# A macaron layer on one core: ScalarE's queue reordered around the turned z and y rows, and VectorE's pairs set behind the x searches

**Profile.** One profiled execution on the slowest core, in us unless ns is written; L12 is line 12 of the kernel. 1 busy time (PEld: TensorE's weight loads), 2 busy tenths in 40 slices (PEclk: granted clock), 3 DMA queues, 4 the chain that ended last, 5 costly groups with the idle time before them and its releaser, 6 DMA issues. The chain is left out here.

```text
span 1603.8 us, 53439 instructions
## 1 busy us (share of the span) xinstructions
PE 1505.8 (94%) x20960; PEld 1335.3 (83%) x20960; DVE 1519.2 (95%) x5932; ACT 1146.2 (71%) x3028; POOL 572.4 (36%) x423
## 2 busy tenths in 40 slices
PE   2999999999999999999999899999999999999998
PEld 1788888988889878888888888789878988778897
DVE  5999899999999999999999999999999999999994
ACT  5578878876887778677768777787778665556642
POOL 3222245433343532364225433333532354221222
PEclk8999999999999999999999999999999999999999
DMA  5111101111101111011110111101111011110011
GB/s 183 28 29 28 28 5 26 29 28 28 28 3 29 28 35 28 3 35 28 35 28 2 35 29 35 28 2 35 28 35 35 3 35 35 35 35 20 22 33 38
DMA packets 26155, 48.51 MB, mean 30 GB/s; under 512 B 4529, under 2 KB 5681, under 8 KB 25777
## 3 DMA queue, kind: packets, MB, share of 16 engines
q1 hardware_dynamic: 25904, 45.11, 10.9%
HBM read 7.34 MB, written 4.19 MB: 7 GB/s over the span
## 5 line engine op out<-in xcount | busy, mean ns | idle before, releaser
L548 PE MATMUL acc<-upw,sg 128*128 128x128 f32 x4096 | 485.3, 277 | 0.0
L548 PEld LDWEIGHTS acc<-upw,sg 128*128 128x128 f32 x4096 | 470.6, 192 | 2.6
L507 PE MATMUL stream<-xs,down 128*128 128x128 f16 x2048 | 362.2, 223 | 35.2 <-ACT flipped L737 20.6
L630 ACT ACTIVATE sg<-stream 128x512 f32<-128x512 f32 x512 | 302.6, 597 | 96.1 <-PE stream L509 72.5
L508 PE MATMUL stream<-xs,down 128*128 128x128 f16 x2048 | 361.9, 223 | 0.0
L509 PE MATMUL stream<-xs,down 128*128 128x128 f16 x2048 | 361.7, 223 | 0.0
L966 POOL TENSOR_TENSOR x_all<-x_all,x_t 128x512 f32<-128x512 f32 x32 | 40.7, 1273 | 739.0 <-DVE hot_b L1174 725.1
L535 PEld LDWEIGHTS gate<-vbd,hot_b 128*128 128x128 f16 x8192 | 256.9, 98 | 51.3 <-DMA vbd<-vw 37.2
L1174 DVE TENSOR_TENSOR hot_b<-iota_b,b 128x4096 f16<-128x4096 f16 x128 | 297.6, 2348 | 0.0
L535 PE MATMUL gate<-vbd,hot_b 128*128 128x64 f16 x8192 | 265.7, 194 | 27.9 <-DMA vbd<-vw 18.8
L1182 DVE TENSOR_TENSOR sg<-sg,gate 128x1024 f32<-128x1024 f32 x192 | 232.0, 1216 | 40.0 <-PE gate L535 40.0
(11 more groups left out here) (143 smaller groups left out, 2824.9 us busy)
## 6 DMA issues: line engine op xcount, KB each, us to landing
vbd<-vw SPq DMA_DIRECT2D x128, 192.0 KB, 3.6
vbd<-vw SPq DMA_DIRECT2D x128, 64.0 KB, 2.0
out<-x_all SPq DMA_DIRECT2D x16, 256.0 KB, 2.1
x_all<-x SPq DMA_DIRECT2D x1, 3584.0 KB, 12.5
sg<-down_t SPq DMA_DIRECT2D x1, 1024.0 KB, 7.4
x_all<-x SPq DMA_DIRECT2D x1, 512.0 KB, 3.9
sg<-w_gu_t SPq DMA_DIRECT2D x1, 256.0 KB, 5.3
w_qkv<-w_qkv_t SPq DMA_DIRECT2D x1, 192.0 KB, 3.6
```

Of the source, the lines that this page charges most:

```text
L507: pe.matmul(o, down[:, 0, e], xs[:, odd, 0, tok], start=True, stop=False)
L548: pe.matmul(acc[:, t, :], sg[:, t % 2, a, :], upw[:, a, :], start=(a == 0), stop=False)
L630: act.activation(sg[:, t % 2, 4 * j:4 * j + 4, :].rearrange("p a t -> p (a t)"), bank(f"down {t}", m, j), ACT.Silu).then_inc(dn_out, 1)
```

**Timings so far.**

| | before |
|---|---|
| median of 3 runs, us | 1608.11 (1603.97 to 1608.97) |
| profiled execution, us (span) | 1605.9 (1603.8) |
| TensorE matmul busy | 1505.8 us, 94% |
| VectorE busy | 1519.2 us, 95% |
| ScalarE busy | 1146.2 us, 71% |
| GpSimd busy | 572.4 us, 36% |
| mean granted TensorE clock | 0.983 of full speed |

**Reference program.**

```python
x = x + 0.5 * ffn(layernorm(x))
x = x + attn(layernorm(x))
x = x + 0.5 * ffn(layernorm(x))

def ffn(z):                       # 2048 experts, 4 heads, 8 of 128 x 128 key pairs
    q = (z @ w_queries.T).reshape(b, t, 2, h, n)
    sim = einsum('btphn,hkpn->pbthk', q, keys)
    sx, ix = top_k(sim[0], 8);  sy, iy = top_k(sim[1], 8)
    scores, pos = top_k((sx[..., :, None] + sy[..., None, :]).reshape(..., 64), 8)
    indices = take((ix[..., :, None] * 128 + iy[..., None, :]).reshape(..., 64), pos)
    ew = silu(einsum('btd,bthkd->bthk', z, down_embed[indices])) * softmax(scores)
    experts = einsum('bthk,bthkd->btd', ew, up_embed[indices])
    return (silu(z @ w_gate.T) * (z @ w_up.T)) @ w_down.T + experts

def attn(x):
    q, k, v = split(rms_norm(x) @ w_qkv.T)
    w = exp(rms_norm(k));  y = cumsum(w * v) / (cumsum(w) + 1e-6)
    u, g = split((sigmoid(rms_norm(q)) * y) @ w_swiglu.T)
    return x + (u * silu(g)) @ w_out.T
```

**Change tried.** Seven moves, with no arithmetic added or taken away. On ScalarE: `take_y` goes ahead of `take_residual`; the gain rows (x scaled in place for attention's residual) leave `mix_rows` and go to the next slot, as do the squares of q and k (`mean_squares`); adding one to exp(-q) leaves `exponentials` and goes to the next slot; the copy of tile 2's lent gate stands between attention's sums and its squares. On GpSimd, attention's inverse roots wait until VectorE has written the pairs of the next slot. On VectorE, the pairs follow the last tile's x searches.

```diff
-            def mix_statistics(m):
+            def mix_sums(m):
                 act.wait_ge(res_d, order.index((0, m)) + 1)
                 wait(act, r12_d, 2 * m)
                 wait(act, shift_d, m)
                 for t in range(TPB):
                     act.activation(scaled[:, t, :], x_all[:, m * TPB + t, :], ACT.Identity, scale=-1.0 / P,
                                    accum_out=mix_centre[:, t:t + 1]).then_inc(mcentre_d, 1)
+
+            def mix_squares(m):
                 for t in range(TPB):
                     act.wait_ge(mcentre_d, TPB * m + t + 1)
                     act.activation(unused[:, t, :], scaled[:, t, :], ACT.Square, scale=-1.0 * P,
...
                 for t in range(TPB):
                     act.activation(z_buf[:, t, :], x_all[:, m * TPB + t, :], ACT.Identity, scale=r12[:, 1, t:t + 1],
                                    bias=shift_12[:, 1, t:t + 1]).then_inc(z_d, 1)
+
+            def gain_rows(m):
+                act.wait_ge(r12_d, 2 * m + 2)
+                act.wait_ge(shift_d, m + 1)
+                act.wait_ge(z_d, TPB * m + TPB)
                 for t in range(TPB):
                     xv = x_all[:, m * TPB + t, :]
                     act.activation(xv, xv, ACT.Identity, scale=gain_x[:, t:t + 1],
...
                     act.activation(e_q, e_q, ACT.Exp, scale=rqk[:, t:t + 1]).then_inc(eq_d, 1)
+
+            def finish_queries(m):
+                buf = m % 4
                 act.wait_ge(eq_d, 5 * m + 4)
                 act.activation(flat(q_exp[:, buf]), flat(q_exp[:, buf]), ACT.Copy, bias=1.0).then_inc(eq_d, 1)
...
+                for m in mixed(n, 4):
+                    take_y(m)
                 if n >= 1:
                     take_residual(n - 1)
-                for m in mixed(n, 4):
-                    take_y(m)
                 if nxt:
                     take_sims(n + 1, 2)
                 if cur:
                     take_down(n, 1)
                 for m in mixed(n, 4):
                     take_gate(m)
+                for m in mixed(n, 2):
+                    finish_queries(m)
+                for m in mixed(n, 1):
+                    mean_squares(m)
+                    gain_rows(m)
                 if cur:
                     lend_gate(n, 1)
...
                 for m in mixed(n, 0):
-                    mix_statistics(m)
+                    mix_sums(m)
                 if cur:
                     lend_gate(n, 2)
+                for m in mixed(n, 0):
+                    mix_squares(m)
                 if second and n > -2:
                     normalise(n + 2)
...
                 for m in mixed(n, 0):
                     take_qkv(m)
-                for m in mixed(n, 0):
-                    mean_squares(m)
...
                     weigh_lent(n, 2)
+                if nxt:
+                    pool.wait_ge(tail_d, at(n + 1, "pairs_b"))
                 for m in mixed(n, 0):
                     mix_scales(m)
...
                 if nxt:
+                    best_there(n + 1, 3)
+                    where_x(n + 1, 3)
                     pairs(n + 1)
-                    where_x(n + 1, 3)
                     for h in range(H):
                         where_y(n + 1, 3, h)
```

**Estimate beforehand.** TensorE and VectorE were taken to bound the kernel together; from gains of 28 and 30 us that do not simply add it took 24 us, plus 1 us outside: 1608 - 25 = 1583 us, range 1567 to 1601.

**After the run.**

| | before | after |
|---|---|---|
| median of 4 runs, us | 1607.82 | 1561.66 (1561.25 to 1562.43) |
| profiled execution, us (span) | 1605.9 (1603.8) | 1562.4 (1560.7) |
| TensorE matmul busy, us | 1505.8 | 1491.1 |
| TensorE idle in the span, us | 98.0 | 69.6 |
| VectorE busy, us | 1519.2 | 1494.7 |

Idle is the span less the busy time. Either engine accounts for the 43.1 us of the span: TensorE 28.4 us of idle and 14.7 us of busy time, VectorE 18.6 us of idle and 24.5 us of busy time.

The account below looks back on a forecast made before the run.

Parts of the forecast that it names:

- Where the time goes: Whole kernel: TensorE and VectorE bound it together, each waiting for the other once per slot.
- TensorE's term: Between 100 and 1240 us: about 28 of TensorE's 34.2 us behind ScalarE's z and y copies go, capping the stretch.
- VectorE's wait term: Between 100 and 1240 us: VectorE's 24.6 us behind the gate matmuls shrink by about 18 us.
- VectorE's pairs: First pair sum, 100 to 1240 us: at half or more of 23, 1.44 us mostly goes, 12 of 17 us.
- The sum: TensorE's 28 us and VectorE's 30 us do not simply add: 24 us, as some waits return, and 1 us outside.
- The strongest way to the other side: ScalarE's moved work delays the copy of tile 1's lent gate; 1 us in 16 slots without gain makes 1624 us.

**Why the direction was right and the size wrong.**

**The main cause.** The kernel gained 46 us mostly because ScalarE copies the transposed (turned) z and y rows out of PSUM in time, so that TensorE no longer stops before the experts and no longer falls to half clock at those stops. With ScalarE's z and y moves alone the kernel took 1572.7 us, 33 us less than the kernel before beside it (1605.3 us). Taken out of the whole change singly, the z part (gain rows and add-one moved to the next slot) cost 26 us, the y part (y ahead of the residual, squares of q and k moved) some 12 us and the earlier copy of tile 2's gate 7 us.

**Where the time goes: right.** The prediction said that TensorE and VectorE bound the kernel together and that the gain of each is capped by the other. Moving the pairs alone freed 23.3 us of VectorE's work and gave 9 us, since 13.4 us came back as waits; VectorE then stood before ScalarE's copies and the gates. Only that each waits for the other once per slot is too much: between 100 and 1240 us of the kernel before, with 23 pair sums, VectorE waited 15 times for the gates, and TensorE 4 times for VectorE's products.

**TensorE's term: the step that failed.** The prediction put TensorE's gain at 28 us, all of it idle time behind ScalarE's copies, and took that as the cap of the whole stretch; half clock behind the stops was put at nothing, without a reason. TensorE's idle time fell by 28.4 us over the span (98.0 to 69.6), but its matmul time also fell, by 14.7 us with the same instructions. The nine spells at a granted clock of 0.50, the lower of its two levels (1.2 against 2.4 GHz), are gone between 100 and 1500 us, and the profile's mean clock gives 13 us for the whole run. So the cap was 43 us, not 28. The price of one spell was measured with the z part put back: the slot takes 49.7 us without a stall, 51.6 us with a 2.5 us stall and 53.1 us with stall and spell. The rows that would have shown it were in the trace of before: the granted clock is 0.54 over the 2.7 us that follow the 2.33 us stop. The Trainium skill, TensorE: Matmul & The Clock Gate, Part 1: The HAM clock gate, lists two states of this clock, 1.2 and 2.4 GHz; the granted 0.50 and 1.00 agree.

That the idle time came out so near to the 28 us is partly luck. The waits for the two copies fell by 32.2 us (34.2 to 2.0) between 100 and 1240 us of before, and 6.5 us came back behind VectorE's products (4.0 to 10.5). The prediction had waits return at the weight DMA; there TensorE's fell, from 18.8 to 16.0 us over the whole run.

**VectorE's wait term: right.** Between 100 and 1240 us the wait for the gates was to shrink by about 18 us, as the gates come late by the same stall; it fell from 24.6 to 6.7 us. With ScalarE's z and y moves alone it fell from 40.0 to 14.9 us over the whole run, and with the pair moves alone it stayed at 40.8 us, which bears the reason out.

**VectorE's pairs: right in kind, sized at less than half.** The prediction gave 12 us to the first pair sum (VectorE's sum of the best x and y scores), expecting it to be freed at half of the 23 slots between 100 and 1240 us. In these slots it fell from 34.8 to 10.3 us: 13 slots in which it had taken 1.86 us or more gave 21.0 us of that, the other ten 3.5 us. Over all 32 slots it fell from 42.8 to 14.1 us, 28.7 us, of which 5.2 us came back at a later instruction with two SBUF inputs, the one that writes `step_x` (7.5 to 12.7 us): GpSimd's work, now behind the pairs, lies beside this instruction in six slots. VectorE's busy time fell by 24.5 us in all. Before, a sum that started while GpSimd's product of the lent gate was under way ended 0.3 us behind it; after the change the product ends before the sum starts, or at most 0.3 us later. With the copy of the gate put back behind the squares 18.4 us of the stall returned, and the sum again ended 0.3 us behind the product. The Trainium skill, GPSIMD Engine Reference, 1. Specifications, has GpSimd's SBUF interfaces shared with VectorE, in contention with instructions that have two SBUF inputs; the pair sum has two, and the trace agrees. How the rest of the time divides between the later pairs and GpSimd's wait for them was not tried.

**The sum: its rule was right, its terms too small.** The prediction held that the gains of the two engines do not add, took 24 us from terms of 28 and 30 us, and kept 4 us for waits that return. They did not add: TensorE gave 43.1 us and VectorE 43.1 us, and the span fell by 43.1 us. But TensorE's term was 28.4 us of idle time and 14.7 us of matmul time, and VectorE's was 18.6 us of idle and 24.5 us of busy time. The returning waits are within these figures. The two groups of moves do nearly add: 33 us for ScalarE's z and y moves and 9 us for the pair moves, against 46 together.

**The strongest way to the other side** was a late copy of tile 1's lent gate, behind the work moved into the next slot. It did not show: ScalarE's waits for the gates fell from 212.3 to 143.8 us in total, so the moved work went into time in which it had waited, and TensorE's gate matmuls after the change wait for the weight DMA and VectorE, not for ScalarE.

**What to carry to other kernels.**

Price a stop of TensorE by the stretches behind it as well as by its idle time: the granted clock after the gap tells whether the restart cost as much again. When work of a third engine delays a copy that frees a bank, move it to where that engine waits anyway. Where the duration of one VectorE instruction varies, as the pair sum's did from 0.415 to 2.369 us, look for a GpSimd instruction that ends just ahead of it, and for the VectorE instruction that will lie beside GpSimd's work once the first is out of its way.

**What was not expected of the hardware.**

Stops of 2.3 to 2.4 us were followed by half clock in some slots and not in others: of the 14 waits of 1.7 us or more for the two copies in the kernel before, eight were, and with the z part put back three of eight stops of 2.5 us or more. Two stops of 2.54 and 2.53 us fell on either side. So a change that removes such stops also removes a cost that cannot be counted as the same for each.
